# Start-up of a fused cross-attention and gated-FFN kernel: earlier and longer spins, later weight loads, one scaling moved to VectorE

### Which function is being tuned?

```python
# x (8, 256, 256), ctx (8, 120, 256), all float32
n = layernorm(x)                                 # eps 1e-5
x = x + (gelu_tanh(n @ ctx.T) * (n @ ctx.T)) @ ctx      # per batch: w1 = v1 = w2 = ctx
n = layernorm(x)
h = silu((n @ w1.T) * w1_s) * ((n @ w2.T) * w2_s)       # 256 -> 1024, ternary weights
h = gelu((h @ h1.T) * h1_s)                             # 1024 -> 1024
h = gelu((h @ h2.T) * h2_s)                             # 1024 -> 1024
x = x + (h @ w3.T) * w3_s                               # 1024 -> 256
```

### Which lines change?

- TensorE's spins read a new 128x256 bf16 buffer of zeros that VectorE writes as its first instruction, in place of the identity matrix, which GpSimd builds in two steps. They are 18 ahead of the first transpose, 1 and 1 around the two `weigh_half`, and 7 behind them.
- GpSimd issues both halves of w1 and w2 behind the two half rstds of batch 0, without waiting for ScalarE's table; before, the first went ahead of them.
- SyncE issues the input of batch 1 one place earlier, and that of batch 2 without waiting for the first half of w1 and w2.
- GpSimd scales only the first half of batch 1; VectorE scales the second, between `gate_half(0)` and `gate_half(1)`.

```diff
-SPIN = (13, 8)
+SPIN = (18, 1, 1, 7)
...
+        pad = sb("pad", [128, 256], bf16)
...
             eng.dma_start(cf[:, 0, 0, :, :], ctx_feat[:, 0, 0, :, :]).then_inc(e_cf, 16)
+            load_x(1)
             eng.dma_start(ct[:, 0, 0, :], ctx_tok[:, 0, :]).then_inc(e_ct, 16)
-            load_x(1)
             eng.dma_start(cf[:, 0, 1, :, :], ctx_feat[:, 0, 1, :, :]).then_inc(s_cf[0], 16)
             eng.dma_start(ct[:, 0, 1, :], ctx_tok[:, 1, :]).then_inc(s_ct[0], 16)
+            load_x(2)
             eng.dma_start(sc[:, :], cols).then_inc(s_sc, 16)
             eng.wait_ge(s_w12[0], 16)
-            load_x(2)
             load_x(3)
...
-            eng.wait_ge(s_tab, 1)
-            load_w12(0)
             rstd_half(0, 0)
             rstd_half(0, 1)
-            load_w12(1)
+            for i in range(2):
+                load_w12(i)
             rstd(0, 1)
             eng.wait_ge(s_rs[0], 2)
-            for j in range(2):
-                eng.tensor_scalar(xn[0][:, 1, j, :], xs[:, 2 + j, :], mv[:, 0, 1, j, 0:1], rs[:, 0, 1, j:j + 1],
-                                  ALU.subtract, ALU.mult).then_inc(s_xn[0], 1)
+            eng.tensor_scalar(xn[0][:, 1, 0, :], xs[:, 2, :], mv[:, 0, 1, 0, 0:1], rs[:, 0, 1, 0:1],
+                              ALU.subtract, ALU.mult).then_inc(e_xn, 1)
...
             def scale(norm, b):
-                if (norm, b) == (0, 2):
-                    eng.wait_ge(s_tr[0], 2)
-                elif b >= 2:
+                if b >= 2:
                     eng.wait_ge(s_tr[norm], b - 1)
                 eng.wait_ge(s_mv[norm], b + 1)
                 eng.wait_ge(s_rs[norm], b + 1)
-                for j in range(2):
+                for j in range(1 if (norm, b) == (0, 1) else 0, 2):
...
+            eng.memset(pad[:, :], 0.0).then_inc(s_pad, 1)
...
             gate_half(0)
+            scale(0, 1)
             gate_half(1)
...
-            pad = ident[:, :].bitcast(bf16)
-            eng.wait_ge(s_id, 2)
-            spin(SPIN[0])
+            eng.wait_ge(s_pad, 1)
+            spin(SPIN[0])
+            eng.wait_ge(s_id, 2)
             turn_half(0, 0)
             turn_half(0, 1)
             score_half(0)
             score_half(1)
+            spin(SPIN[1])
             weigh_half(0)
+            spin(SPIN[2])
             weigh_half(1)
-            spin(SPIN[1])
+            spin(SPIN[3])
```

More of the change, by code:

```diff
@@ L130, in xattn_ffn @@
         s_chk = [sem(f"s_chk{i}") for i in range(4)]
-        s_id, s_one, s_mh, s_eps = sem("s_id"), sem("s_one"), sem("s_mh"), sem("s_eps")
+        s_id, s_one, s_mh, s_eps, s_pad = sem("s_id"), sem("s_one"), sem("s_mh"), sem("s_eps"), sem("s_pad")
         s_st = [sem("s_st1"), sem("s_st2")]
@@ L138, in xattn_ffn @@
         s_s, s_o = sem("s_s"), sem("s_o")
-        e_mv, e_rs, e_tr, e_xt, e_s = (sem(f"e_{n}") for n in ("mv", "rs", "tr", "xt", "s"))
+        e_mv, e_rs, e_xn, e_tr, e_xt, e_s = (sem(f"e_{n}") for n in ("mv", "rs", "xn", "tr", "xt", "s"))
         e_gl, e_h, e_o, e_x2, e_X0 = (sem(f"e_{n}") for n in ("gl", "h", "o", "x2", "X0"))
@@ L146, in xattn_ffn @@
         s_m4, s_y, s_y2, s_out = sem("s_m4"), sem("s_y"), sem("s_y2"), sem("s_out")
-        s_tab, s_ab, s_fl, s_fp, s_ft = sem("s_tab"), sem("s_ab"), sem("s_fl"), sem("s_fp"), sem("s_ft")
+        s_ab, s_fl, s_fp, s_ft = sem("s_ab"), sem("s_fl"), sem("s_fp"), sem("s_ft")
         g_w, g_in, g_out = sem("g_w"), sem("g_in"), sem("g_out")
@@ L546, in table @@
             def table(func):
-                eng.activation(spare[:, :], mhalf[:, :], func).then_inc(s_tab, 1)
+                eng.activation(spare[:, :], mhalf[:, :], func)
             def copy_t(b):
@@ L1211, in turn @@
                 for j in range(2):
-                    eng.wait_ge(s_xn[norm], 2 * b + j + 1)
+                    if (norm, b, j) == (0, 1, 0):
+                        eng.wait_ge(e_xn, 1)
+                    else:
+                        eng.wait_ge(s_xn[norm], 2 * b + j + (0 if norm == 0 and b >= 1 else 1))
                     for c in range(2):
```

### Where does the old version spend its time?

One profiled execution on the slowest core, in us unless ns is written; L12 is line 12 of the kernel. 1 busy time (PEld: TensorE's weight loads), 2 busy tenths in 40 slices (PEclk: granted clock), 3 DMA queues, 4 the chain that ended last, 5 costly groups with the idle time before them and its releaser, 6 DMA issues.

```text
span 330.1 us, 4723 instructions
## 1 busy us (share of the span) xinstructions
PE 322.9 (98%) x1627; PEld 272.8 (83%) x1627; DVE 263.8 (80%) x492; ACT 217.9 (66%) x367; POOL 42.7 (13%) x68
## 2 busy tenths in 40 slices
PE   7999999999999999999999999999999999999994
PEld 5799888888868888889998888888887888888994
DVE  4696996896995999998679566398899798987594
ACT  3556557655795886778834555977689687775840
POOL 4446011000000012103020002000000000110000
PEclk9999999999999999999999999999999999999998
DMA  7899999947747754745107033345575863453003
GB/s 235 277 332 221 207 273 382 362 159 278 238 168 259 245 199 127 199 157 171 49 2 254 3 127 127 130 127 191 201 237 192 286 233 127 127 139 117 0 32 105
DMA packets 23213, 60.22 MB, mean 182 GB/s; under 512 B 1680, under 2 KB 7568, under 8 KB 20624
## 3 DMA queue, kind: packets, MB, share of 16 engines
q0 software_dynamic: 13440, 37.75, 38.1%
q1 hardware_dynamic: 9744, 22.11, 20.0%
HBM read 49.36 MB, written 6.29 MB: 169 GB/s over the span
## 4 chain that ended last, share of the span: by engine, by line
PE 87%; DVE 6%; DMA 3%; issue 2%; ACT 1%; POOL 1%; SPq 0%; DVEq 0%; ACTq 0%
PE P L1306 53%; PE P L1258 18%; PE P L1335 9%; DMA SLY<-in_w 2%; PE P L1230 2%; PE P L1214 2%; PE P L1222 2%; DVE H L908 1%; DVE TR L913 1%; DVE H L929 1%; DMA xs<-in_x 1%; PE P L1407 1%; ACT TR L604 1%; PE P L1400 1%; POOL rs L432 1%
## 5 line engine op out<-in xcount | busy, mean ns | idle before, releaser
L1306 PE MATMUL P<-TR,WR 128*128 128x512 f32 x896 | 205.9, 390 | 0.3 <-DVE H L929 0.3
L1306 PEld LDWEIGHTS P<-TR,WR 128*128 128x128 f32 x896 | 167.5, 188 | 36.3 <-DVE H L929 1.1
L604 ACT ACTIVATE TR<-H 128x512 fp32r<-128x512 f32 x112 | 68.1, 626 | 30.0 <-DVE H L908 27.3
L913 DVE TENSOR_TENSOR TR<-H,TR 128x512 fp32r<-128x512 f32 x112 | 73.7, 685 | 8.3 <-ACT TR L604 6.6
L1258 PE MATMUL P<-X,W 128*128 128x512 f32 (+1 forms) x320 | 62.8, 352 | 0.1
L1258 PEld LDWEIGHTS P<-X,W 128*128 128x128 f32 x320 | 51.8, 189 | 8.0 <-DVE X L850 0.5
L908 DVE TENSOR_TENSOR H<-H 128x512 f32<-128x512 f32 x64 | 41.9, 682 | 0.0
L886 DVE SCALAR_TENSOR_TENSOR H<-P,sc,SLY 128x512 f32<-128x512 f32 (+1 forms) x40 | 25.2, 638 | 18.1 <-PE P L1258 10.2
L594 ACT ACTIVATE SLY<-P,sc 128x512 f32<-128x512 f32 (+1 forms) x40 | 23.7, 601 | 18.2 <-PE P L1258 14.7
L618 ACT ACTIVATE H<-P 128x512 f32<-128x512 f32 x48 | 27.7, 592 | 10.7 <-PE P L1306 10.7
L638 ACT ACTIVATE H<-H,sc 128x512 f32<-128x512 f32 x40 | 27.4, 713 | 10.7 <-DVE H L929 10.7
(11 more groups left out here) (73 smaller groups left out, 187.5 us busy)
## 6 DMA issues: line engine op xcount, KB each, us to landing
WR<-blocks_h POOLq DMA_DIRECT2D x16, 1024.0 KB, 5.0
WR<-in_h POOLq DMA_DIRECT2D x12, 1024.0 KB, 5.2
H<-in_h POOLq DMA_DIRECT2D x8, 512.0 KB, 12.0
blocks_h<-H SPq DMA_DIRECT2D x4, 1024.0 KB, 6.5
SLY<-in_h SPq DMA_DIRECT2D x8, 512.0 KB, 4.1
SLY<-in_w SPq DMA_DIRECT2D x6, 512.0 KB, 4.1
W<-in_w POOLq DMA_DIRECT2D x2, 1024.0 KB, 7.6
WR<-in_w POOLq DMA_DIRECT2D x2, 1024.0 KB, 5.9
```

The source lines that it names most:

```text
L604: eng.activation(TR[:, f % RING, 0, :], operand(c, L, s, kk), ACT.Copy).then_inc(s_hi, 1)
L913: eng.tensor_tensor(TR[:, f % RING, 1, :], operand(c, L, s, kk), TR[:, f % RING, 0, :].bitcast(f32), ALU.subtract).then_inc(s_lo, 1)
L1306: out_ = eng.matmul(bank(c, L, s, m)[:, :], WR[r % WRING][:, at:at + 128], TR[:, f % RING, h, :], start=(s in FRESH[L] and kk == 0 and h = ...
```

### How fast was the old version?

| | before |
|---|---|
| time, median of 3 (lowest, highest) | 331.74 us (331.25, 332.62) |
| the profiled execution: its time / its span | 331.95 us / 330.1 us |
| TensorE busy (share of span) | 322.9 us (98%) |
| VectorE / ScalarE / GpSimd busy | 263.8 / 217.9 / 42.7 us |
| granted TensorE clock, mean | 0.997 |
| TensorE matmul idle behind 20 us, put down to another engine | 0.3 us, once, on VectorE |
| first matmul of `layer1` | 13.96 us |
| DMA busy share, first 16.5 us (tenths, two slices) | 7, 8 |

### What happened to the run time?

The edit hardly moved the run time (-0.41%).

The kernel after took 330.87 us (median of 20 executions, 330.00 to 331.67), the kernel before 332.09 us in the same set (20, 331.00 to 333.76). The ratio is 0.9959, with a 95% interval of 0.9946 to 0.9973: faster by 1.36 us (0.41%); the two medians lie 1.22 us apart.

The account below looks back on a forecast made before the run. TensorE was taken to bind from 13.96 us, batch 0's chain before that. The clock's 1.4 to 1.5 us, less 0.4 for scaling, plus about 0.1 for queueing, summed to 1.2 us: 330.5 us, range 329.4 to 331.8.

Parts of the forecast that it names:

- TensorE binds from layer 1 on, so what layer 1 starts earlier the end gains: From 13.96 us on TensorE hardly idles; moving layer 1's first matmul moves the end by the same amount.
- 18 unbroken spins would have the clock up by the first transpose: Ahead of batch 0's attention: new spins start near 1.05 us, fill to about 4.9, and the clock has risen by then.
- Halving TensorE's work on the chain gives back 1.4 to 1.5 us: Second half's chain, batch 0: about 0.25 us from the transpose, 0.6 each from scores and second product, at 2.4 GHz.
- The old 13 spins leave the clock low: Before the first transpose: old spins run 1.55 to 4.51 us; batch 0's 4.43 us of TensorE work runs at 1.2 GHz.
- VectorE's scaling ahead of the second gate costs 0.4 us: Scaling of batch 1 waits for GpSimd's rstd, ends near 7.9 us; the gate could start at 7.5, so 0.4 lost.
- GpSimd's scaling of batch 1 was given no weight as a limit: Forecast names GpSimd only for its 0.71 us rstd, which VectorE's scaling waits for; it has no term for GpSimd's scaling.
- The first half of w1 and w2 lands near 12.6 us, just ahead of the need: Weights for layer 1: issued near 5.0 us, landing 7.6 us later; the second half is needed some 4 us later.
- The order of loads was costed only for what it might delay: Loads of w1 and w2: weights landing late by another 0.6 us was part of the 332.7 us case.

### Why the prediction came out as it did

The kernel gained 1.36 us (0.41%, 0.27 to 0.54) in one set of executions and 0.8 us (0.24%, 0.15 to 0.33) in another. The main cause is that TensorE's first matmul of layer 1 starts earlier, at 13.18 us in place of 13.96 in the profiles, because the clock is up during most of batch 0's attention and nothing else then stands in the way. The numbers that show the clock, each a ratio to the kernel before on the same chip: with the new loads and scaling but no spins ahead of the first transpose the kernel measured 1.0000 (331.28 us, layer 1 at 13.86), with the new spins as well 0.9976 (330.27 us, layer 1 at 13.30). The number that shows the rest: the new spins alone measured 0.9999.

The forecast was 330.5 us, 1.2 us under before. It was built of these steps.

- **TensorE binds from layer 1 on, so what layer 1 starts earlier the end gains.** This held: from the start of layer 1 to the end of the span the eight profiles of the experiments have 315.4 to 315.9 us, whenever layer 1 started. The profiled pair of before and after has 316.14 and 316.52 us, since both executions waited near 94 us for a late load of data for a check, so this single pair of spans (0.4 us apart) understates the gain.
- **18 unbroken spins would have the clock up by the first transpose.** This held in two of the five profiled executions that have the new spins (transposes of 272 to 329 ns a record) and failed in three, the kernel after among them: there the clock rose near 6.9 us, in the middle of the scores (eight records in 1.41 us, two of them at 421 to 541 ns, six near 273).
- **Halving TensorE's work on the chain gives back 1.4 to 1.5 us.** This term was too large. The forecast followed the second half of batch 0; in both profiles the path goes through the first half's second product and then VectorE's addition, statistics and second addition. In the profile after, the transposes ran at 1.2 GHz and gave nothing by the clock. The scores gave 0.27 of their 0.6 us: the second product of the first half started at 7.99 in place of 8.26 us, as it then waited for ScalarE and VectorE's gate. The product gave 0.46 of its 0.6 (1.14 to 0.68 us). Together that is the 0.7 to 0.8 us found at layer 1. By the times with and without first spins the term is 0.8 us (ratios 0.9976 and 1.0000) to 1.0 us (medians, on two chips).
- **The old 13 spins leave the clock low.** The forecast took one profile for all executions. With the old spins and the rest of the change, four of twelve times were 329.91 to 330.81 us and eight 331.20 to 331.81, and a profile from the first group shows a rise near 5.5 us and the scores in 1.10 us. With no spins at all ahead of the first transpose, twelve times lie in 331.04 to 331.73 us. So the new spins don't seem to make the kernel's best time better (329.98 us against 329.91) but most executions like the best: all five profiled executions with them had the clock up by the middle of the scores. That the slower eight had a late rise is argued, as none of them was profiled. The Trainium skill, "TensorE: Matmul & The Clock Gate", section "What's actually happening", says that the monitor behind the clock runs freely and isn't reset when a kernel starts, so that the point of the rise varies from run to run. The traces agree that it varies: with the same 13 spins it lay near 5.5 us in one execution and near 10.5 us in another.
- **VectorE's scaling ahead of the second gate costs 0.4 us.** It held the gate by 0.1 us in the profile after (operand at 7.96 us, gate at 8.08) and cost nothing at layer 1, since TensorE was still on the first half's product until 8.66 us. With the old order of loads it held the gate by 0.8 us, as VectorE waited for the rstd of an input that came 0.8 us later, and about 0.6 us of that reached the path.
- **GpSimd's scaling of batch 1 was given no weight as a limit.** It is what caps the gain of the spins alone: there GpSimd scaled batch 1 from 7.99 to 10.4 us, and batch 0's rstds, ready to run from 9.54, waited for it. Two parts of the change take it out of the way, the move of half the scaling and the earlier input of batch 1, and neither is the sole condition: with only the scaling put back the kernel measured 0.9988 of before (330.73 us), with only the loads put back 0.9984, with both put back 0.9999, and with the whole change 0.9976. The steps between 0.9976 and the two single ones are 0.3 to 0.4 us, about half the width of the intervals, so what each of the two parts gives alone is known only roughly.
- **The first half of w1 and w2 lands near 12.6 us, just ahead of the need.** It landed near 12.5 in the profile after, between 10.4 and 13.0 in the other profiles with the new order of loads, and once it was the path, for 0.3 us. A still quicker batch 0 would run into it.
- **The order of loads was costed only for what it might delay.** It may also take the longest times away. In a profiled execution of the old order without first spins batch 1's input landed 5.8 us after its issue instead of 3.4 to 3.7, VectorE's gates queued behind it, and layer 1 started at 16.52 us. The Trainium skill, "DMA: Bandwidth & Descriptors", section "Issuing engines are not separate DMA queues", says that transfers issued by different engines run on the same 16 DMA engines and interleave. The trace agrees in so far as the late input (issued at 2.58 us, landed at 8.4) was under way together with the first half of w1 and w2 (issued at 2.84), which the new order issues 2.1 us later; which of them held the other it doesn't show.

The forecast time was close in part by luck, because two errors met: the gain from the clock was put 0.4 to 0.7 us too large, and the loss from the scaling 0.3 to 0.4 us too large. So layer 1 was forecast near 12.8 us and started at 13.18 and 13.30. The part of the first set's gain over 0.8 us fits a larger share of long times of the kernel before (nine of its 20 times are over 332.2 us, four of 81 in the later sets), but none of those executions was profiled, so that share is argued and not shown. Nor is it shown that the order of loads removes them: of 24 executions with the old order and the new spins none took more than 332.04 us.

What stays open: whether the earlier start or the closed gap of 0.47 us brings the clock up in more executions, as 15 old spins in the old arrangement measured 1.0002 while GpSimd capped them.

### What carries over to other kernels?

A change made of several parts can be worth more than their sum: here clock, GpSimd and one input were three paths of nearly equal length. The new spins alone (0.9999) only uncovered GpSimd, and the rest alone (0.9995) kept the late clock in most executions; the trace of each, read up to the instruction that ended last, and the spread of its times told that. Before a cost is called present or absent from one profile, look at the spread of the times: two groups of times can be two kinds of execution, and a change may pay only by making the longer kind rarer. On an engine that works in order, data that may land late doesn't belong ahead of work that the critical path waits for.

### What did the runs show of the hardware?

- With unbroken spins since 1.04 us the clock rose between about 4.8 and 7.0 us in five executions. It rose near 10.5 us in an execution whose 13 spins were followed by 0.47 us of idle time, near 5.5 us in another execution with the same 13 spins, and near 9 us in one with no spins, whose first matmul started at 5.05 us. The profile's granted clock read 1.00 throughout; only the durations (421 against 272 ns for a spin) tell.
- In the execution where TensorE idled 1.42 us ahead of the second product, the spins from 11.64 us on and the transposes up to 14.8 us still ran at 1.2 GHz.
- The same 1 MB load from the same place in the new order landed between 5.5 us (issue near 4.9, landed near 10.4) and 8.1 us after its issue in different executions.
- A subtract-and-multiply of 128x256 floats took 1.2 to 1.35 us on GpSimd and 0.41 us on VectorE.
